# Perceiver layer, last tile of the cross-attention: the value products of the last exchanged group come one group later

### Which function is being tuned?

```python
def _L0_xattn_ref(x, context, context_mask, Wq, Wk, Wv, Wo):   # x: 32 x 64 x 512
    q = (x @ Wq).reshape(B, N, HEADS, hd).transpose(0, 2, 1, 3)        # 16 heads of 32
    k = (context @ Wk).reshape(B, M, HEADS, hd).transpose(0, 2, 1, 3)
    v = (context @ Wv).reshape(B, M, HEADS, hd).transpose(0, 2, 1, 3)
    scores = jnp.einsum('bhid,bhjd->bhij', q, k) * scale
    scores = jnp.where(context_mask[:, None, None, :], scores, max_neg)
    attn = jax.nn.softmax(scores, axis=-1)
    out = jnp.einsum('bhij,bhjd->bhid', attn, v)
    return out.transpose(0, 2, 1, 3).reshape(B, N, DIM) @ Wo
...
x = x + _L0_xattn_ref(_layernorm(x), ctx_768, mask, xWq, xWk, xWv, xWo)
x = x + _L0_attn_ref(_layernorm(x), wq, wk, wv, wo)
x = x + _L0_ffn_ref(x, w_router, W1, b1, W2, b2)
```

### What does the change do?

The value products of the last exchanged group (tile 14, group 3) move from group 0 of the last tile to group 1, between its scores and its items; the output products of tile 14 and their addition go with them. The value products of group 0 of the last tile then come behind item 1 of group 1. The exchange buffers move within the on-chip memory, so that the raw query and key weights have places of their own; their loads go out in tile 0 instead of at the last tile. GpSimd splits the query weights first (once the exchange buffer `blocks0` is free), then the key weights (once `blocks1` is free); the value weights are loaded when the last exchanged value products are done.

```diff
-        blocks = [m(f"blocks{i}", [P, 4, 4, KT, HD], F32) for i in range(2)]
-        turned = [Map(nc, pt_at)("turned0", [P, 4, 4, KT, HD], F32), m("turned1", [P, 4, 4, KT, HD], F32)]
+        blocks = [m("blocks0", [P, 4, 4, KT, HD], F32),
+                  Map(nc, ctx_at + 2 * 4 * DT * D)("blocks1", [P, 4, 4, KT, HD], F32)]
+        turned = [Map(nc, pt_at)("turned0", [P, 4, 4, KT, HD], F32),
+                  Map(nc, kk_at + 2 * 4 * DT * D)("turned1", [P, 4, 4, KT, HD], F32)]
 def pe_scores(pe, g, q, first, last=False):
-            if q == 1 and last:
+            if q == 2 and last:
                 pe.wait_ge(s_x1, g + 1)
 def pe_outputs(pe, g, place=Wo_bank):
             pe.wait_ge(s_Ol, GPT * g)
             if place is Wo_bank:
-                pe.wait_ge(s_mx, 4 * GPT * g + 1)
+                pe.wait_ge(s_mx, 4 * (GPT * g + 1) + 1)
 def pe_last_group(pe, g, q, fill=None, filled=None):
             pe_scores(pe, g, q, False, last=True)
-            if q == 0:
+            if q < 2:
                 pe_exchanged_values(pe, g, q)
             else:
                 pe_values(pe, g, q)
             pe_item(pe, g, q, 0)
             if fill:
                 fill()
+            if q == 1:
+                pe_outputs(pe, g)
             pe_item(pe, g, q, 1)
-            if q == 0:
-                pe_exchanged_values(pe, g, 1)
+            if q == 1:
+                pe_values(pe, g, q)
 ...
             pe_turn(pe, g, q, 1)
-            if q == 0:
-                pe_outputs(pe, g)
 def act_turn(act, g, q, r):
-                act.wait_ge(s_PV, i)
+                act.wait_ge(s_PV, i if i > OWN else OWN - 1)
 def act_last_group(...):
-            act_outputs(act, g, q, 2 if q == 0 else 1)
+            act_outputs(act, g, q, 2 if q < 2 else 1)
 ...
             act_norm(act, g, q, 1)
-            if q == 0:
-                act_outputs(act, g, 1, 2)
+            if q == 1:
+                act_outputs(act, g, q, 1)
 def dve_last_group(dve, g, q, fill=None):
-            dve_outputs(dve, g, q, 2 if q == 0 else 1)
+            dve_outputs(dve, g, q, 2 if q < 2 else 1)
 ...
             dve_inverse(dve, g, q, 3)
-            if q == 0:
-                dve_outputs(dve, g, 1, 2)
+            if q == 1:
+                dve_add(dve, g)
+                dve_outputs(dve, g, q, 1)
             dve_item(dve, g, q, 2)
-            if q == 0:
-                dve_add(dve, g)
-            if q == 1:
+            if q == 2:
                 dve_stats(dve, g)
 def sp_tile(sp, g, first, last):
             if last:
-                sp.wait_ge(s_ex4[3], 256 * (G - 1))
-                for i, r, w in ((1, kw_r, ak), (0, qw_r, aq), (2, vw_r, av)):
-                    sp.dma_start(r[:], w.rearrange("(t p) n -> p t n", p=P)).then_inc(s3_w[i], 16)
+                sp.wait_ge(s_PV, OWN)
+                sp.dma_start(vw_r[:], av.rearrange("(t p) n -> p t n", p=P)).then_inc(s3_w[2], 16)
                 sp_tokens(sp, g, first)
                 return
             sp_context(sp, g, 2, False)
+            if first:
+                sp.dma_start(qw_r[:], aq.rearrange("(t p) n -> p t n", p=P)).then_inc(s3_w[0], 16)
+                sp.dma_start(kw_r[:], ak.rearrange("(t p) n -> p t n", p=P)).then_inc(s3_w[1], 16)
             sp_exchange(sp, g, 0, first)
 def pool_cross(pool):
+            pool.wait_ge(s3_w[0], 16)
+            pool.wait_ge(s_ex4[2], 256 * (G - 1))
+            pool_split(pool, qw_h, qw_l, qw_r)
+            pool_rest(pool, qw_h, qw_l, qw_r, DT)
             pool.wait_ge(s3_w[1], 16)
-            pool.wait_ge(s_PV, OWN)
+            pool.wait_ge(s_ex4[3], 256 * (G - 1))
             pool_split(pool, kw_h, kw_l, kw_r)
             pool.wait_ge(s_KV, ITEMS - 8)
-            pool_rest(pool, kw_h, kw_l, kw_r, DT)
-            pool.wait_ge(s3_w[0], 16)
-            pool_split(pool, qw_h, qw_l, qw_r)
-            pool_rest(pool, qw_h, qw_l, qw_r, 3 * DT)
+            pool_rest(pool, kw_h, kw_l, kw_r, 3 * DT)
 def act_cross(act):
             def first_tokens():
-                act.wait_ge(s3_wp, 2 * DT)
+                act.wait_ge(s3_wp, 4 * DT)
```

More of the change, by code:

```diff
@@ L153, in perceiver_layer @@
         m = Map(nc, ctx_at)
-        blocks = [m(f"blocks{i}", [P, 4, 4, KT, HD], F32) for i in range(2)]
-        turned = [Map(nc, pt_at)("turned0", [P, 4, 4, KT, HD], F32), m("turned1", [P, 4, 4, KT, HD], F32)]
-        assert m.at <= ctx_at + LATER
+        blocks = [m("blocks0", [P, 4, 4, KT, HD], F32),
+                  Map(nc, ctx_at + 2 * 4 * DT * D)("blocks1", [P, 4, 4, KT, HD], F32)]
+        turned = [Map(nc, pt_at)("turned0", [P, 4, 4, KT, HD], F32),
+                  Map(nc, kk_at + 2 * 4 * DT * D)("turned1", [P, 4, 4, KT, HD], F32)]
+        assert ctx_at + LATER <= ctx_end
         s_raw = sem("p2_ctx")
```

### Where does the old version spend its time?

How to read it: one execution, slowest core, us unless ns; L and a number is a source line. 1 busy time by engine, 2 the same in 40 slices (tenths; PEclk the granted TensorE clock), 3 DMA queues, 4 the chain that set the end, 5 groups by cost and what they waited for, 6 DMA issues and landing times.

```text
span 1242.8 us, 32892 instructions
## 1 busy us (share of the span) xinstructions
PE 1208.3 (97%) x12420; PEld 959.8 (77%) x12420; DVE 753.7 (61%) x1813; ACT 639.9 (51%) x1260; POOL 586.0 (47%) x316
## 2 busy tenths in 40 slices
PE   7999999999999999999999998999999998999998
PEld 6876767777777777777777776898999987888786
DVE  4256656756666666666665673566666698637513
ACT  6456646656566556656655664743332356434231
POOL 6822342442533524424334244767566663663551
PEclk9999999999999999999999998999999999999999
DMA  7124554545545545455554555100000003232231
GB/s 281 49 55 127 141 129 129 147 129 147 131 130 152 131 122 152 131 142 135 131 146 129 129 148 168 61 2 2 2 2 0 17 2 104 85 102 85 85 136 68
DMA packets 85387, 129.29 MB, mean 104 GB/s; under 512 B 19536, under 2 KB 23888, under 8 KB 85328
## 3 DMA queue, kind: packets, MB, share of 16 engines
q1 hardware_dynamic: 84896, 127.68, 36.6%
q10 hardware_dynamic: 432, 0.79, 0.2%
HBM read 61.28 MB, written 4.19 MB: 53 GB/s over the span
## 4 chain that ended last, share of the span: by engine, by line
SPq 49%; PE 40%; issue 7%; DVE 3%; DMA 1%; ACT 0%; POOL 0%; POOLq 0%; DVEq 0%
SPq L540 45%; PE psum L2115 7%; PE psum L1762 7%; PE psum L1105 7%; PE psum L1125 3%; PE psum L1094 3%; PE psum L853 3%; PE psum L216 2%; SPq L523 1%; SPq L528 1%; PE psum L1136 1%; PE psum L1144 1%; PE psum L1154 1%; PE psum L276 1%; PE psum L1118 1%
## 5 line engine op out<-in xcount | busy, mean ns | idle before, releaser
L414 DVE CUSTOM_DVE_ANT_0 prob<-psum,mbias 128x512 f32<-128x512 f32 x256 | 165.5, 684 | 205.5 <-PE psum L234 200.8
L333 ACT ACTIVATE prob<-prob,nmx 128x512 f32<-128x512 f32 x256 | 182.7, 714 | 102.1 <-DVE nmx L414 102.1
L339 ACT ACTIVATE prob<-prob,rinv 128x512 f32<-128x512 f32 x256 | 176.5, 713 | 0.1
L437 DVE STREAM_TRANSPOSE blocks<-prob 128x512 f32<-128x512 f32 x240 | 163.0, 698 | 12.6 <-ACT prob L339 12.6
L574 POOL TENSOR_SCALAR ctx_a<-ctx_r 128x1536 fp32r<-128x1536 f32 x16 | 65.5, 4094 | 215.9 <-DMA ctx_r<-in_ctx 181.8
L364 ACT ACTIVATE V<-psum 128x512 f32<-128x512 f32 x120 | 71.7, 598 | 180.0 <-PE psum L216 180.0
L574 POOL TENSOR_SCALAR ctx_b<-ctx_r 128x1536 fp32r<-128x1536 f32 x16 | 65.5, 4093 | 206.5 <-DMA ctx_r<-in_ctx 165.5
L216 PE MATMUL psum<-ctx_b,wk_h 128*128 128x512 f32 x384 | 127.5, 399 | 0.0
L216 PE MATMUL psum<-ctx_a,wk_h 128*128 128x512 f32 x384 | 127.3, 399 | 0.0
L216 PE MATMUL psum<-wv_h,ctx_a 128*128 128x512 f32 x384 | 124.8, 392 | 0.2 <-DVE K L429 0.2
L216 PE MATMUL psum<-wv_h,ctx_b 128*128 128x512 f32 x384 | 124.8, 391 | 0.2 <-DVE K L429 0.2
(11 more groups left out here) (242 smaller groups left out, 2830.4 us busy)
## 6 DMA issues: line engine op xcount, KB each, us to landing
turned<-blocks SPq DMA_DIRECT2D x960, 64.0 KB, 2.0
ctx_r<-in_ctx SPq DMA_DIRECT2D x32, 768.0 KB, 5.1
w_r<-in_L_ffn_W SPq DMA_DIRECT2D x64, 256.0 KB, 2.8
xres<-in_x SPq DMA_DIRECT2D x16, 256.0 KB, 2.7
out<-tok SPq DMA_DIRECT2D x13, 256.0 KB, 3.1
tok<-in_x SPq DMA_DIRECT2D x3, 1024.0 KB, 11.9
mask<-in_mask_BxS_bf SPq DMA_DIRECT2D x32, 64.0 KB, 4.8
tok<-in_x SPq DMA_DIRECT2D x4, 256.0 KB, 3.5
```

The lines of the kernel that those rows point to most:

```text
L333: act.activation(prob[:, r, :], prob[:, r, :], ACT.Exp, bias=nmx[:, r:r + 1], scale=-1.0, accum_out=rsum[:, r:r + 1]).then_inc(s_ex, 1)
L339: act.activation(prob[:, r, :], prob[:, r, :], ACT.Copy, scale=rinv[:, r:r + 1]).then_inc(s_pn, 1)
L414: dve.tensor_tensor_reduce(prob[:, r, :], S_bank[r], mbias[:, b, :], 1.0, 3.0e38, ALU.add, ALU.min, nmx[:, r:r + 1]).then_inc(s_mx, 1)
L437: dve.transpose(blocks[q % 2][:, :, r, :, :].rearrange("p g k n -> p k g n"), prob[:, r, :].rearrange("p (k g n) -> p k g n", g=4, n=HD)). ...
```

### How long did it take before?

| | |
|---|---|
| time, median of 3 | 1244.9 us |
| profiled execution: its own time, span of its trace | 1244.6 us, 1242.8 us |
| PE busy | 1208.3 us, 97% |
| VectorE, ScalarE, GpSimd busy | 753.7, 639.9, 586.0 us |
| chain of waits that ended last | SyncE queue 49% (line 540, the exchanges: 45%), PE 40% |
| PE waiting for exchanges, value products of line 245 | 16.1 us |
| PE waiting behind 800 us, all releasers | 4.4 us (2.6, 0.8, 0.7, 0.3) |
| SyncE queue in tile 0 | last issue before the exchanges ends at 59.73 us, first exchange at 78.15 us |
| the loads of 1024 KB at the start (`tok`) | 11.9 us median from issue to landing |
| GpSimd splits the weights | key 766.25 us, query 777.28 us, value 788.21 us, end 799.2 us |

### Did it help?

Run time stayed within half a per cent, down by 0.38%.

| | before | after |
|---|---|---|
| time, median of 7 runs each | 1244.98 us | 1240.7 us |
| ratio, 95% interval | | 0.9962 [0.9951, 0.9974] |
| profiled execution: own time, span | 1244.6, 1242.8 us | 1241.31, 1239.5 us |
| instructions executed | 32892 | 32894 |
| last tile: first scores to query projection | 747.39 to 799.04: 51.65 us | 748.04 to 793.59: 45.55 us |

The kernel became 4.3 us faster, 0.38%. The two traced executions differ by 3.3 us: the last tile begins 0.65 us later, takes 6.10 us less, and what follows it takes 2.15 us more.

What follows compares the result with a forecast made beforehand. PE was taken to bound the kernel, with one hole in the last tile; closing it (7.9 us) less a new wait (1.5 us) gives 6.4 us, so 1238.5 us, range 1236.2 to 1241.5.

Steps and rivals of the forecast that it cites:

- Main cause: Last tile, group 0: PE idles 5.62 us for the last exchange; moved products would start 1.3 us after it lands.
- The price of the hole: Group 0 of the last tile: 24.01 us against 16.14 needed, so 7.87 us: 5.62 waiting, 2.25 slower matmuls.
- The new wait: Group 1 of the last tile: PE waits about 1.5 us before the output products for VectorE's split.
- The forecast's 6.4 us for the last tile: Net gain forecast from the last tile: 7.9 us for the hole less 1.5 us for the added wait.
- the rest should shift whole: Behind the last tile: PE waits under 5 us in all, so the 6.4 us gain should pass through undiminished.
- The feared loss: Tile 0's queue: early loads hold exchanges until about 84 us, 6 us late, giving 1247 us; slower had chance 0.04.

### Why was the prediction right, and by how much it was off?

The forecast was 1238.5 us (range 1236.2 to 1241.5), faster; 1240.7 us was measured. The direction and the main cause came as forecast, and a term that the forecast had put at nothing took back 2.15 us in the traced execution, about a third of what the last tile gained.

**Main cause, as forecast.** PE is the engine that sets the time, and in the last tile it waited 5.62 us for the last exchange and then ran at a lower granted clock. With the value products of that exchange one group later, the exchange lands near 760.1 us, 1.3 to 1.4 us before PE asks for it at 761.46 us. The last tile went from 51.65 to 45.55 us. The new order alone gave the whole gain (1240.29 us against 1245.24 before), while moved buffers, early loads and earlier weight splits without the new order gave none (1244.78 us against the same 1245.24).

**The price of the hole was right.** The forecast put it at 7.87 us, 5.62 of waiting and 2.25 of slow matmuls behind it, by the length of a group without a hole. With neither hole nor new wait (the output products behind one more item), the group that now has all this work took 16.17 us; the forecast said 16.14 us. In that kernel groups 0 and 1 took 28.50 us together, 7.85 us less than the 36.35 us of the kernel before. The granted clock of the group with the hole was 0.86 before; after the change both groups run at 1.00. How slow the matmuls behind the hole are differs between executions. These are the 5.6 us behind it, in the kernel before, in the one with all but the new order, in the one with moved buffers alone and in the one with a met wait repeated (length, busy time by engine, then granted clock, share and rate of DMA):

```profile
759.48:765.08 5.60, 5.60 (x79) 4.91 (x80) 0.35 (x2) 2.19 (x5) 0.00 (x0) 0.59 0.82 255
758.88:764.48 5.60, 5.59 (x76) 4.74 (x77) 0.35 (x2) 2.19 (x5) 5.60 (x5) 0.50 0.35 122
759.90:765.50 5.60, 5.60 (x76) 4.74 (x77) 0.35 (x2) 2.19 (x5) 0.00 (x0) 0.50 0.78 252
760.55:766.15 5.60, 5.60 (x82) 4.95 (x83) 0.35 (x2) 2.70 (x7) 0.00 (x0) 0.70 0.80 248
```

With idle time of 5.59 to 5.64 us in each, groups 0 and 1 took 36.35, 36.75, 36.99 and 35.79 us. Against 28.50 us the hole cost 7.85, 8.25, 8.49 and 7.29 us, most where the clock was 0.50 and least where it was 0.70. So the close match of 7.87 with 7.85 us holds for the execution that the forecast was worked out from. The lower of PE's two clocks is 1.2 of 2.4 GHz, a granted clock of 0.50. The Trainium skill, page "TensorE: Matmul & The Clock Gate", Part 1, names these two levels, and the trace agrees, with 0.50 behind the hole and 1.00 without it.

**The new wait was right.** The forecast had PE wait about 1.5 us for VectorE's split of the moved products, held up by ScalarE's work on the square root; 1.38 us was measured, at that place and by that path. With the output products one item later the wait vanished, the last tile took 43.80 us, and the kernel 1237.56 us. The forecast's 6.4 us for the last tile compares with 6.10 us measured: the wait cost 1.75 us and not 1.5, since about 0.3 us of busy time went with it when the output products moved.

**The step that failed: "the rest should shift whole".** The forecast took what follows the last tile to be as long as before. From the query projection to the end it took 445.91 us instead of 443.76. Of these 2.15 us, 2.01 us were lost by the start of the second iteration of the self-attention loop, where PE stood still for 1.82 us in this execution. Four of the eight traced kernels have a stop there, of 1.20 to 1.82 us, and they are those with 50 packets on the instruction queue; the other four have 41 packets and no stop. Taking one instruction away from the changed kernel, by moving a wait from scores that already carried three others to a turn that carried two, removed the stop and brought the stretch back to 443.7 us. Repeating a met wait in the kernel before, one instruction more, brought the stop into the old order. Each was traced once. So the change gave back one to two microseconds by the length of PE's instruction stream and not by what its instructions do. The nine packets fall at the loop: between 920 and 980 us, around and behind the jump back, the changed kernel moves nine, and the one with one instruction less none. Without the stop the kernel took 1239.42 us, 0.9 us above the forecast; 0.3 us of these lie in the last tile, as said above, and the rest is less than single runs of that kernel differ by (1237.37 to 1242.52 us).

The Trainium skill, page "Runtime: NRT & Kernel Launch", section "Instruction fetch mechanics", says that engines load their instructions in blocks of 16 KiB, and that a taken branch whose target is not among the blocks held makes the engine wait for a load. The trace agrees as far as it goes: nine packets more and 0.15 MB more, about 17 KB a packet, and a stop at a jump back. Why one instruction decides it, that is, where the loop lies in such blocks, was not measured.

**The feared loss did not come.** The forecast's way to slower was that the two early loads of 1 MB, at 11.9 us each, hold the exchanges up. They landed after 7.7 and 9.8 us, side by side, by 69.9 us, 8 us before the first exchange at 77.94 us.

### What carries over to other kernels?

Price a hole by the same work done elsewhere without one, and not by its idle time alone: here about 5.6 us of idle cost 7.3 to 8.5 us. When work moves past such a hole, look up in the new place which engine hands over its result, and put independent work in between: one item of 2 us in front of the output products took 1.75 us off the last tile, while the moved buffers and early loads gave nothing that the times show. In a kernel with loops that sits near the limit of PE, an extra wait ahead of a loop can cost a microsecond at the loop's jump back; here the packet count of the instruction queue in the two pages showed it. The two remedies together, the output products one item later and the wait moved, were not run.

### What did the runs show of the hardware that had not been expected?

The cost of the jump back switches with one instruction: 41 packets and no stop with the shorter PE stream (32892 executed instructions in the kernel before; one wait more on GpSimd, with the early loads, left it so), 50 packets and a stop of 1.20, 1.23, 1.29 or 1.82 us with the longer one. And the clock behind a wait is not the same in every execution: behind the same wait of 2.1 us at the end of the self-attention PE was granted 0.78 in seven of the eight traced executions and 1.00 in the eighth, and the stretch from there to the next output product took 7.65 us in the kernel before and 6.54 us in that one.
